# Column logits of a soft mixture of experts computed per token tile, with the logit copies placed later

## The diff under test

`col_logits(j)` becomes `col_logits(j, t)`: the same three split products, for the 128 columns of one token tile each. The first tile's groups of pairs 0 to 2 are issued ahead of the second tile's transposes (`routed_t(1)`), that of pair 3 behind them, and the four groups of the second tile after that; the maximum still waits for a pair's second tile. The first dispatch transposes come after all column logits instead of ahead of the last pair's. Filler products (`keep_warm`, on zeros) change in number and place. On ScalarE the copies of the logits move behind later steps, and the rounding of the fourth dispatch moves ahead of the last two copies. On VectorE the second rounding of expert weights moves behind the two row maxima.

```diff
--- before.py
+++ after.py
@@ -743,19 +743,19 @@
                                      accum_out=comb_sum[:, t:t + 1]).then_inc(row_exp_ready, 1)
 
             col_exponentials(0)
-            copy_logits(0)
             col_exponentials(1)
-            copy_logits(1)
             split_dispatch(0)
             col_exponentials(2)
             split_dispatch(1)
             col_exponentials(3)
+            copy_logits(0)
             copy_inputs(0)
             split_dispatch(2)
+            copy_logits(1)
+            split_dispatch(3)
             copy_logits(2)
             copy_logits(3)
             copy_inputs(1)
-            split_dispatch(3)
             row_exponentials(0)
             copy_inputs(2)
             row_exponentials(1)
@@ -1115,9 +1115,9 @@
 
             dve.wait_ge(col_psum, EP)
             round_weights(0)
-            round_weights(1)
             row_maximum(0)
             row_maximum(1)
+            round_weights(1)
 
 
             split_combine(0)
@@ -1488,26 +1488,22 @@
             contexts(1, 1, 0)
             contexts(1, 1, 1)
             projection(1, 1)
-            routed_t(0)
-            keep_warm(11, bank[7])
-            routed_t(1)
-            keep_warm(3, bank[1])
-
-
-            def col_logits(j):
-
+            def col_logits(j, t):
+
+                cols = slice(t * P, (t + 1) * P)
                 for s in range(2):
-                    e, to = 2 * j + s, bank[j][:, s * S:(s + 1) * S]
+                    e, to = 2 * j + s, bank[j][:, s * S + t * P:s * S + (t + 1) * P]
                     slots = slot_t[:, :, e * SLOTS:(e + 1) * SLOTS]
 
                     for c in range(C):
-                        nc.tensor.matmul(to, slots.hi[:, c], xt3.hi[:, c], start=(c == 0), stop=False)
-                        nc.tensor.matmul(to, slots.lo[:, c], xt3.hi[:, c], start=False, stop=False)
+                        nc.tensor.matmul(to, slots.hi[:, c], xt3.hi[:, c, cols], start=(c == 0), stop=False)
+                        nc.tensor.matmul(to, slots.lo[:, c], xt3.hi[:, c, cols], start=False, stop=False)
                     if (j, s) == (0, 0):
-                        pe.wait_ge(xt3_lo, T)
+                        pe.wait_ge(xt3_lo, t + 1)
                     for c in range(C):
-                        m = nc.tensor.matmul(to, slots.hi[:, c], xt3.lo[:, c], start=False, stop=(c == C - 1))
-                m.then_inc(col_psum, 1)
+                        m = nc.tensor.matmul(to, slots.hi[:, c], xt3.lo[:, c, cols], start=False, stop=(c == C - 1))
+                if t == T - 1:
+                    m.then_inc(col_psum, 1)
 
             def transpose_dispatch(j):
                 pe.wait_ge(col_norm_ready, j + 1)
@@ -1541,12 +1537,22 @@
                     m = nc.tensor.transpose(pair_of_banks(2 * t)[:, e * SLOTS:(e + 1) * SLOTS], row_exp[:, t, e * SLOTS:(e + 1) * SLOTS], ident)
                 m.then_inc(comb_psum, 1)
 
+            routed_t(0)
+            keep_warm(2, bank[7])
+            pe.wait_ge(xt3_hi, 1)
+            col_logits(0, 0)
+            col_logits(1, 0)
+            col_logits(2, 0)
+            routed_t(1)
+            col_logits(3, 0)
             pe.wait_ge(xt3_hi, T)
-            col_logits(0)
-            col_logits(1)
-            col_logits(2)
+            col_logits(0, 1)
+            col_logits(1, 1)
+            col_logits(2, 1)
+            col_logits(3, 1)
+            keep_warm(2, bank[7])
             transpose_dispatch(0)
-            col_logits(3)
+            keep_warm(4, bank[7])
             transpose_dispatch(1)
             fill_slots(0)
             transpose_dispatch(2)
```

## What the kernel has to compute

```python
xn = rmsnorm(x, norm_gamma)
sn = rmsnorm(slot_embeds, slot_norm_gamma)
logits = jnp.einsum('bnd,esd->bnes', xn, sn)
dispatch = jax.nn.softmax(logits, axis=1)                       # over the tokens
combine = jax.nn.softmax(logits.reshape(b, n, e * s), axis=-1)  # over the slots
slots = jnp.einsum('bnd,bnes->besd', xn, dispatch)
h = jax.nn.gelu(jnp.einsum('besd,edh->besh', slots, w1) + b1[None, :, None, :], approximate=False)
eo = (jnp.einsum('besh,ehd->besd', h, w2) + b2[None, :, None, :]).reshape(b, e * s, DIM)
out = jnp.einsum('bmd,bnm->bnd', eo, combine)
```

## Where the time went without the edit

| | before |
|---|---|
| time, median of 3 (lowest to highest) | 164.88 us (164.65 to 164.94) |
| profiled execution: its own time, span of the profiled core | 164.87 us, 163.1 us |
| TensorE (PE) busy | 154.4 us, 95% |
| ScalarE (ACT) busy | 109.6 us, 67% |
| VectorE (DVE) busy | 97.3 us, 60% |
| GpSimd (POOL) busy | 84.9 us, 52% |
| granted TensorE clock, all cores | 1.0 |
| chain that ended last, by engine | PE 65%, DVE 11%, ACT 11% |

### Its profile

The page is one execution under the profiler, slowest core; times in us unless marked ns, Lnnn a source line. Parts: engine busy times, 40 slices in busy tenths (PEclk is TensorE's granted clock), DMA queues, the critical chain, the costliest instruction groups (busy, mean ns, idle before and its releaser), DMA issues.

```text
span 163.1 us, 4059 instructions; the slowest of 8 cores (161.9 to 163.1 us)
## 1 busy us (share of the span) xinstructions
PE 154.4 (95%) x1573; PEld 135.0 (83%) x1573; DVE 97.3 (60%) x226; ACT 109.6 (67%) x341; POOL 84.9 (52%) x76
## 2 busy tenths in 40 slices
PE   7899999999999999988889999989999999999993
PEld 7779777777778767565788899989999999999992
DVE  4385966269468958998737859366343252414352
ACT  3088777999647749695218972999966868685700
POOL 4269445984826605574330008960858567393800
PEclk9999999999999999999999999999999999999999
DMA  4999999920000009999991000000699994000001
GB/s 80 222 294 295 318 299 303 286 97 0 4 0 0 6 4 277 276 278 320 304 301 56 0 0 4 0 0 0 205 287 291 330 272 168 0 4 0 0 0 64
DMA packets 13986, 23.02 MB, mean 141 GB/s; under 512 B 784, under 2 KB 11024, under 8 KB 13840
## 3 DMA queue, kind: packets, MB, share of 16 engines
q1 hardware_dynamic: 13968, 22.77, 46.5%
HBM read 22.51 MB, written 0.26 MB: 140 GB/s over the span
## 4 chain that ended last, share of the span: by engine, by line
PE 65%; DVE 11%; ACT 11%; DMA 3%; issue 3%; DVEq 2%; POOL 2%; SPq 1%; POOLq 0%
PE banks L1570 13%; PE banks L114 9%; PE banks L115 8%; PE banks L116 8%; PE banks L1242 6%; PE banks L1303 4%; DMA queries<-in_queries 3%; DVE neg_max L864 3%; ACT col_prob L720 3%; PE banks L1167 2%; PE banks L1200 2%; PE banks L1332 2%; DVE w_split_hi L1083 1%; ACT row_exp L742 1%; ACT log L726 1%
## 5 line engine op out<-in xcount | busy, mean ns | idle before, releaser
L391 POOL TENSOR_TENSOR prob<-prob,rsum 128x512 f32<-128x512 f32 (+2 forms) x24 | 23.9, 1002 | 18.2 <-DVE rsum L871 14.0
L573 ACT ACTIVATE prob<-banks,neg_max 128x256 f32<-128x256 f32 (+1 forms) x64 | 26.1, 429 | 6.4 <-DVE neg_max L864 5.9
L503 POOL TENSOR_TENSOR w_split_lo<-early_w,w_split_hi 128x2048 fp32r<-128x2048 f32 x4 | 19.1, 4787 | 19.1 <-DVE w_split_hi L1083 13.9
L1089 DVE TENSOR_TENSOR hid_lo<-banks,hid_hi 128x512 fp32r<-128x512 f32 x16 | 11.1, 692 | 24.7 <-ACT hid_hi L780 24.7
L503 POOL TENSOR_TENSOR w_split_lo<-late_w,w_split_hi 128x2048 fp32r<-128x2048 f32 x4 | 18.4, 4588 | 13.2 <-ACT w_split_hi L785 13.2
L775 ACT ACTIVATE banks<-banks,lasting 128x128 f32<-128x128 f32 x64 | 17.9, 345 | 3.0 <-PE banks L1570 2.7
L114 PE MATMUL banks<-w_split_hi,hid_hi 128*128 128x256 f32 x64 | 18.7, 292 | 0.5 <-DVE hid_lo L1089 0.5
L116 PE MATMUL banks<-w_split_lo,hid_hi 128*128 128x256 f32 x64 | 18.1, 283 | 0.0
L115 PE MATMUL banks<-w_split_hi,hid_lo 128*128 128x256 f32 x64 | 18.1, 283 | 0.0
L864 DVE TENSOR_REDUCE neg_max<-banks 128x2 f32<-128x512 f32 (+1 forms) x24 | 15.5, 672 | 3.5 <-PE banks L1242 2.9
L1570 PE MATMUL banks<-inp,early_w 128*128 128x128 f32 x128 | 14.9, 275 | 0.0
(11 more groups left out here) (172 smaller groups left out, 397.5 us busy)
## 6 DMA issues: line engine op xcount, KB each, us to landing
early_w<-in_w SPq DMA_DIRECT2D x8, 1024.0 KB, 13.2
late_w<-in_w SPq DMA_DIRECT2D x8, 1024.0 KB, 15.3
slot_emb<-in_slot_embeds SPq DMA_DIRECT2D x1, 1024.0 KB, 13.5
b<-in_b SPq DMA_DIRECT2D x1, 1024.0 KB, 7.3
cross_kv<-in_cross_kv SPq DMA_DIRECT2D x1, 641.0 KB, 8.8
cross_q<-in_cross_q SPq DMA_DIRECT2D x1, 641.0 KB, 10.9
values<-in_values SPq DMA_DIRECT2D x1, 384.0 KB, 6.6
out<-in_out SPq DMA_DIRECT2D x1, 384.0 KB, 9.0
```

The costliest lines, as they stand in the source:

```text
L391: nc.gpsimd.tensor_tensor(rows, rows, along(rsum[:, g % ROWS, own], "p (s a) -> p s a", (P, own.stop - own.start, size), a=1), ALU.mult).t ...
L503: nc.gpsimd.tensor_tensor(part.lo[:], w2_of(e), part[:].hi_value(), ALU.subtract).then_inc(w2_lo, 1)
L573: m = nc.scalar.activation(prob[:, r, s * size:(s + 1) * size], score_bank(g)[:, s * size:(s + 1) * size], ACT.Exp, bias=neg_max[:, r, s:s ...
```

## Measured

Run time went up by 8.7%.

The changed kernel takes 179.09 us (median of 4, 177.72 to 179.89) against 164.91 us before in the same comparison: a ratio of 1.0872, 95% interval 1.0839 to 1.0905. The forecast was 167.6 us, at most 168.7.

What follows compares the result with a forecast made beforehand. It took the chain from TensorE's column logits through ScalarE to the row maximum, 79 to 105 us, as the bound: copies 5.7 us later, up to 2.9 won back, +2.8 us, giving 167.6 us, range 166.3 to 168.7.

Steps and rivals of the forecast that it cites:

- It begins near 80.2, stops for the low half of that tile until 81.44: TensorE's first-tile column logits: their head start must pay for doubled work, with 32 products left ahead of the second tile's transposes.
- The one other outcome: TensorE's 128-column rounded products issue in half the fillers' time: about 163.3 us; faster by over 0.2% given 0.05.
- rounded products of 128 columns cost as much as those of 256: TensorE's column logits: some 0.12 us per product either way, so the work doubles from 5.8 to about 11.5 us.
- the first column maximum: After the column logits of the first pair's two tiles: moves from 85.33 to about 88.4 us.
- the end of the last logit copy: On ScalarE, ahead of the row transposes: last copy near 101.4 us against 95.7.
- the first row exponential: On ScalarE, behind the row maximum: goes from 100.81 to about 103.6 us.
- win back up to 2.9 us: Row maximum no longer waits for the second 1.2 us weight rounding: wins back up to 2.9 of 5.7 us.
- let the experts follow the row exponential: TensorE works without a gap behind the row maximum, so the first expert's delay reaches the end in full: +2.8 us.
- the sum: Whole kernel: 5.7 us later last copy, up to 2.9 us won back at the row maximum, +2.8 us in all.

## Afterwards

### Why the prediction missed the time

**The main cause.** The forecast added up durations at the full TensorE clock, and the changed kernel loses the clock. With nine of the eleven filler products (on zeros) between the two tiles' transposes gone, and the first tile's column logits in their place, TensorE pauses 0.64 us after the first four logit products. The granted clock falls from 1.0 to 0.5 on 21 of 32 cores, and it stays there for some 24 us on the slowest core, because the stream of 128-column rounded products that follows keeps TensorE busy without bringing it back: with 256-column products in its second half the clock was back 2.3 to 4.9 us after the first of them. The spans show it: 166.1 us for a core that kept the clock, 177.0 us for one that lost it, in the same execution. With three fillers put into the pause, and nothing else changed, the clock was kept on 32 of 32 cores and the kernel took 168.91 us instead of 179.09, or 1.0216 times the kernel before instead of 1.0872 times.

**The step that failed.** The prediction said of the first tile's column logits on TensorE: "It begins near 80.2, stops for the low half of that tile until 81.44", and let them go on from there at the same pace; it counted the pause as its own length, and the nine removed fillers as nothing. The pause was there (80.50 to 81.13 us). Its price was another 9 to 11 us on the six cores of the profiled execution that lost their clock. The one other outcome that the prediction worked out was a faster time, should narrow products be cheaper than the fillers; it named no way to a time above its range. The profile before had the hint: 22 passes of products on zeros between two transposes, with the clock at 1.0. With them cut to four passes in the kernel before, and the logits left wide, the clock fell on 23 of 32 cores and the kernel took 167.16 us instead of 165.28.

The Trainium skill, "TensorE: Matmul & The Clock Gate", section "What's actually happening", has the clock throttled by default, with activity releasing it. The two levels (1.0 and 0.50 in the windows) and the return during wide products agree with it. The 16 us with TensorE busy for 16.00 us at 0.50 do not agree with a plain reading of activity as busy time; the measurement decides. The same page's section "A second HAM failure mode: psum-queue depth-cycling" tells of short idle times that recur between groups of matmuls and make the clock swing between its two levels. Here one pause of 0.64 us, with a wait of 0.49 us that ended 1.6 us ahead of it, went with one fall.

**What was right.** That rounded products of 128 columns cost as much as those of 256 was read from the fillers before, 0.12 us each; real ones start 0.11 us apart at full clock, and with them alone in the kernel before the first two column maxima came 2.68 us apart instead of 1.44 and the kernel took 168.80 us, 3.9 us more. On a core at full clock, counted from the first tile's transposes, the first column maximum came 2.9 us later than before (forecast: 3.1), the end of the last logit copy 5.2 (5.7) and the first row exponential 2.5 (2.8).

**What the copies and the weight rounding were worth.** The prediction had the row maximum win back up to 2.9 us by no longer waiting for the second weight rounding of 1.2 us, and let the experts follow the row exponential, +2.8 us. The exponential did win back 2.7 us on its copies, 1.1 of it because TensorE's transposes of the logits now start right behind the last copy, where before they stood 1.2 us behind it. But the experts did not follow the exponential. At full clock TensorE began those transposes 4.1 us and the first expert 4.2 us later than before, and the first output product 3.45 us later; the 0.7 us between are a wait in front of that product, mostly for VectorE, that was gone. That the sum came near this was in part luck, as the path was another. With the pause filled, which leaves the schedule as it was and keeps the clock, the kernel took 3.6 us more than before. ScalarE's and VectorE's new order alone, in the kernel before, gave 0.3 us (164.53 us, ratio 0.9982). It brings the row exponential 1.2 us forward, but TensorE then works on the first expert until 104.04 us, while that exponential's last result is there at 102.4, and the transposes wait for TensorE. The gain was put on a path on which another engine ended last.

**What stays open.** The runs show that the narrow rounded stream did not bring the clock back and the wide one did. They don't show what in the narrow stream makes the difference, nor why some cores of an execution kept the clock through the same pause (0.60 us on core 7, which kept it, 0.59 us on core 1, which lost it). No run has a pause of 0.6 us ahead of wide products, or the pause without the earlier wait of 0.49 us ahead of the first tile's transposes, so what the fall needs besides the pause is open. The narrow stream alone, without a pause, lowered nothing: 32 of 32 cores kept the clock.

### What to carry to other kernels

Look at filler products as part of the schedule: before work is moved forward on TensorE, ask which wait it will meet there, and fill that wait with products, here three of 0.22 us that saved some 10 us. Compare the spans of all cores with their granted clock before explaining any time; one core at the full clock tells what the schedule alone costs. Don't split rounded products of 256 columns into two of 128: each half costs the whole (5.8 us of column logits became 10.8), and after a pause such a stream did not bring the clock back.

### What was not expected of the hardware

- A pause of 0.6 us ahead of narrow rounded products, 1.6 us behind a wait of 0.5 us, took the granted clock from 1.0 to 0.5 on 21 of 32 cores; with the pause filled, on none of 32.
- TensorE ran at 0.50 from 84 to 100 us while it was busy for 16.00 of 16 us with 128-column rounded products. With 256-column products in the second pass the clock came back 2.3 to 4.9 us after the first of them.
- With a pause of 2.5 us ahead of transposes, fillers and 256-column products the clock fell too, inside the pause or up to 1.4 us after it, and was back 1.2 to 4.0 us after the first wide product.
- VectorE's rounding of 128x2048 weights took 1.22 us with GpSimd idle, and 2.66 us when it began while GpSimd was in the middle of the low half of the other weights: with the new order alone in the kernel before, GpSimd's operation ended at 102.21 us (97.65 + 4.56) and the rounding at 103.29, 1.08 us later; on core 0 of the changed kernel the two ends are 105.50 and 106.59 us. It looks as if the rounding made next to no headway until GpSimd was done. Where the rounding began first, as in the kernel before (97.29 us against GpSimd's 98.58), two took 2.35 us.
